# Moving VectorE's statistics scratch and the transposed weights into a PSUM bank, and the decays ahead of the projections

**Profiler page.** One profiled execution on the slowest core, in us unless ns is written; L12 is line 12 of the kernel. 1 busy time (PEld: TensorE's weight loads), 2 busy tenths in 40 slices (PEclk: granted clock), 3 DMA queues, 4 the chain that ended last, 5 costly groups with the idle time before them and its releaser, 6 DMA issues. The chain is left out here.

```text
span 318.7 us, 5339 instructions; the slowest of 8 cores (315.0 to 318.7 us)
## 1 busy us (share of the span) xinstructions
PE 290.8 (91%) x1696; PEld 179.3 (56%) x1696; DVE 283.5 (89%) x441; ACT 220.6 (69%) x409; POOL 166.2 (52%) x191
## 2 busy tenths in 40 slices
PE   5999998999986899989999999999898988987993
PEld 5889985676973555547756544466332334472331
DVE  3878264999999999999999999999999999999863
ACT  4399546664965856876899597468777688855762
POOL 0052734561569694866885595737196673051100
PEclk9999999999999999999999999999999999999588
DMA  6952454004641030231130100122100010000012
GB/s 172 316 163 80 114 147 152 3 25 120 167 125 58 0 99 1 74 96 51 45 110 2 34 27 19 47 64 70 48 22 22 28 40 22 22 22 0 25 52 86
DMA packets 14914, 22.05 MB, mean 69 GB/s; under 512 B 2336, under 2 KB 11552, under 8 KB 14880
## 3 DMA queue, kind: packets, MB, share of 16 engines
q1 hardware_dynamic: 14064, 21.03, 22.5%
q10 hardware_dynamic: 816, 0.60, 0.7%
HBM read 12.00 MB, written 4.82 MB: 53 GB/s over the span
## 5 line engine op out<-in xcount | busy, mean ns | idle before, releaser
L1362 DVE TENSOR_TENSOR_SCAN states<-decay_ps,states,terms 96x448 f32<-96x448 f32 x96 | 103.9, 1126 | 0.8
L1024 PE MATMUL conv_ps<-planes,wmat_hi 128*128 128x196 f16 x576 | 78.7, 250 | 0.6 <-POOL planes L863 0.6
L1024 PE MATMUL conv_ps<-planes,wmat_lo 128*128 128x196 f16 x288 | 71.9, 250 | 0.0
L1372 DVE SCALAR_TENSOR_TENSOR states<-terms,eu,states 96x896 f32<-96x896 f32 x56 | 63.6, 1158 | 0.1
L1024 PEld LDWEIGHTS conv_ps<-planes,wmat_hi 128*128 128x128 f16 x576 | 52.9, 98 | 18.1 <-issue 16.8
L882 POOL TENSOR_TENSOR yfirst<-states 96x448 f32<-96x448 f32 x28 | 32.8, 1181 | 41.1 <-ACT states L772 23.5
L884 POOL TENSOR_TENSOR states<-states 96x448 f32<-96x448 f32 x26 | 33.2, 1278 | 34.6 <-ACT states L772 34.6
L1030 PE MATMUL v_ps<-ring,wg 96*96 96x448 f32 x80 | 41.4, 599 | 2.2 <-DVE terms L1342 1.2
L1030 PE MATMUL k_ps<-ring,wg 96*96 96x448 f32 x88 | 41.2, 550 | 0.6 <-ACT th L764 0.3
L770 ACT ACTIVATE states<-states 96x448 f32<-96x448 f32 x56 | 31.7, 566 | 10.0 <-DVE states L1372 10.0
L863 POOL TENSOR_TENSOR planes<-xwin,planes 128x496 f16<-128x496 f32 (+2 forms) x24 | 28.1, 1175 | 12.0 <-ACT planes L737 11.9
(11 more groups left out here) (141 smaller groups left out, 444.0 us busy)
## 6 DMA issues: line engine op xcount, KB each, us to landing
xpix<-in_pix_dram SPq DMA_DIRECT2D x12, 392.0 KB, 5.7
out_dram<-res SPq DMA_DIRECT2D x28, 168.0 KB, 1.9
ring<-xpix SPq DMA_DIRECT2D x42, 98.0 KB
xwin<-in_win_dram SPq DMA_DIRECT2D x4, 496.0 KB, 4.9
xwin<-in_win_dram SPq DMA_DIRECT2D x4, 480.0 KB, 4.8
xwin<-in_win_dram SPq DMA_DIRECT2D x4, 464.0 KB, 4.6
ring<-xpix ACTq DMA_DIRECT2D x6, 98.0 KB
terms<-in_taps_dram SPq DMA_DIRECT2D x1, 320.0 KB, 8.5
```

The lines of the kernel that those rows point to most:

```text
L1024: last = pe.matmul(conv_ps[t % 2][:, side * PLANE:(side + 1) * PLANE], tap, view[:, bh:bh + BI, bw:bw + BJ], start=(at == 0), stop=(at == ...
L1362: dve.tensor_tensor_scan(state[:, buf(n, g), skip:size], aw.broadcast_to([C, size - skip]), pixels(term, n, g, 1, skip), first, ALU.mult, ...
L1372: dve.scalar_tensor_tensor(both, pixels(terms, n, g, pair=True), eu[:, 0:1], both, ALU.mult, ALU.add).then_inc(s_sums, 1)
```

**Starting point.**

| | before |
|---|---|
| median of 3 runs (lowest to highest) | 320.24 us (320.08 to 322.76) |
| the profiled execution: its time, and the span of its slowest core | 320.5 us, 318.7 us |
| spans of its eight cores | 315.0 to 318.7 us |
| busy over the span: PE, DVE, ACT, POOL | 91%, 89%, 69%, 52% |
| DVE busy from 28 to 34 us | 3.18 of 6.00 us |
| DVE busy from 90 to 280 us | 187.64 of 190.00 us |
| PE busy from 28 to 34 us, and from 90 to 280 us | 6.00 of 6.00 us, 177.56 of 190.00 us |

**Task.**

```python
def _gn(v, G=32, eps=1e-05): ...          # group norm over 3 channels x 56 x 56, no scale or shift
def _L0_conv_ref(x, w3, w5, w7): ...      # depthwise 3x3, 5x5, 7x7, on 32 channels each

def _L1_conv_ref(x, Wk, Wv, Wr, Wo, ln_g, ln_b, w_decay, u):
    B, C, H, W = x.shape
    xs = jnp.transpose(x.reshape(B, C, H * W), (0, 2, 1))
    k, v, r = (jnp.einsum('btc,dc->btd', xs, M) for M in (Wk, Wv, Wr))
    real_w = -jnp.exp(w_decay)
    x_fwd = wkv_scan(real_w, u, k, v)     # a recurrence over the 3136 pixels
    x_bwd = jnp.flip(wkv_scan(real_w, u, jnp.flip(k, 1), jnp.flip(v, 1)), 1)
    h = jax.nn.sigmoid(r) * 0.5 * (x_fwd + x_bwd)
    mu = jnp.mean(h, axis=-1, keepdims=True)
    var = jnp.var(h, axis=-1, keepdims=True)
    h = (h - mu) * jax.lax.rsqrt(var + LN_EPS) * ln_g + ln_b
    out = jnp.einsum('btc,dc->btd', h, Wo)
    ...

x = x + _L0_conv_ref(_gn(x), w3, w5, w7)
x = x + _L1_conv_ref(_gn(x), Wk, Wv, Wr, Wo, ln_g, ln_b, w_decay, u)
```

**Patch.**

`decays.0` moves up on ScalarE's list, to behind `high.0.5`. The tiles `wt`, `bn2` and `worst` lie in the bank `decay_ps`, beside the column `aw`; the chains of the statistics write part of their intermediate values there too. VectorE waits for all three counts of `s_decay` before its first write into the bank: in `projections`, and in `stats2` of the first image. An operation of VectorE reads at most one of its two tensors from that bank, so some values are made twice, in SBUF and in PSUM, and `wabs` is made by two operations.

```diff
--- before.py
+++ after.py
@@ -232,7 +232,7 @@
 ACT_ORDER = """
     spread.0.0-3 scale1.0 scales.0 windows.0.0-3 high.0.0 spread.0.4 windows.0.4 high.0.1 windows.0.5 spread.0.5
     windows.0.6 high.0.2 windows.0.7-9 spread.0.6 windows.0.10 spread.0.7 windows.0.11 high.0.3 scale1.1
-    high.0.4-5 to.0.1 scales.1 to.0.3 windows.1.0-2 high.1.0 to.0.5 decays.0 windows.1.3 high.1.1 to.0.7 to.0.9
+    high.0.4-5 decays.0 to.0.1 scales.1 to.0.3 windows.1.0-2 high.1.0 to.0.5 windows.1.3 high.1.1 to.0.7 to.0.9
     to.0.11 windows.1.4-6 scale2.0 high.1.2 windows.1.7-8 biased.0.0 exp.0.0 high.1.3 biased.0.1 exp.0.1
     windows.1.9 biased.0.2 exp.0.2 windows.1.10 exp.0.3 biased.0.3 windows.1.11 exp.0.4 biased.0.4 invert.0.0
     exp.0.5 biased.0.5 high.1.4 exp.0.6 biased.0.6 gates.0 gate.0.0-1 high.1.5 gate.0.2-6 logs.0 invert.0.1-2
@@ -362,7 +362,6 @@
         wmat = [sb(f"wmat_{part}", [P, N_TAPS // PHASES, CG, PHASES], F16) for part in ("hi", "lo")]
         cst = sb("cst", [P, C_COLS], F32)
         msk = sb("msk", [P, MASK_OFF[3]], F16)
-        wt = sb("wt", [C, 3 * C], F32)
         wg = sb("wg", [C, 2, 3 * C], F32)
         wabs = sb("wabs", [C, 2 * C], F32)
         wol = sb("wol", [C, C], F32)
@@ -385,8 +384,6 @@
         log_var1 = sb("log_var1", [CG, GROUPS], F32)
         scales1 = sb("scales1", [CG, 2 * GROUPS], F32)
         scales1_all = sb("scales1_all", [P, 2, 2 * GROUPS], F32)
-        bn2 = sb("bn2", [P, PAIRS, 6], F32)
-        by_group2 = bn2[:, :, :].rearrange("p t (e s) -> p (t e) s", e=2)
         placed2 = sb("placed2", [P, GROUPS, 2 * PHASES], F32)
         parts2 = sb("parts2", [C, 3 * PHASES], F32)
         mv2 = sb("mv2", [C, 2], F32)
@@ -399,7 +396,6 @@
         norms = sb("norms", [C, NB2], F32)
         kvr_bias = sb("kvr_bias", [C, 2, 3], F32)
         bnd = sb("bnd", [C, 2], F32)
-        worst = sb("worst", [C, 2], F32)
         tick = sb("tick", [C, 1], F32)
         viol = sb("viol", [C, 4], F32)
         flag = sb("flag", [1, 1], I32)
@@ -423,6 +419,15 @@
         k_ps, v_ps = bank("k_ps"), bank("v_ps")
         ln_ps, o_ps, decay_ps, small_ps = bank("ln_ps"), bank("o_ps"), bank("decay_ps"), bank("small_ps")
         aw = decay_ps[0:C, 0:1]
+
+
+        dev1_ps = decay_ps[:, 16:16 + GROUPS]
+        squares2_ps = decay_ps[0:C, 32:32 + NB2]
+        worst = decay_ps[0:C, 48:50]
+        bn2 = decay_ps[:, 64:64 + 6 * PAIRS].rearrange("p (t s) -> p t s", s=6)
+        by_group2 = bn2.rearrange("p t (e s) -> p (t e) s", e=2)
+        wt = decay_ps[0:C, 128:128 + 3 * C]
+        parts2_ps = decay_ps[0:C, 432:432 + 2 * PHASES]
 
         def ln_bank(n, t):
 
@@ -460,7 +465,7 @@
         s_neg1 = sem("s_neg1"); s_log1 = sem("s_log1"); s_shift1 = sem("s_shift1")
         s_spread1 = sem("s_spread1"); s_scales1 = sem("s_scales1")
         s_bn2 = sem("s_bn2"); s_placed = sem("s_placed"); s_parts = sem("s_parts"); s_taken = sem("s_taken")
-        s_squares = sem("s_squares"); s_log2 = sem("s_log2"); s_rsq2 = sem("s_rsq2")
+        s_squares = sem("s_squares"); s_kept = sem("s_kept"); s_log2 = sem("s_log2"); s_rsq2 = sem("s_rsq2")
 
         s_hi = sem("s_hi"); s_lo = sem("s_lo"); s_conv = sem("s_conv"); s_x1 = sem("s_x1")
 
@@ -1212,12 +1217,14 @@
             def projections(_):
 
                 dve.wait_ge(s_tr, 1)
-                dve.tensor_copy(wt[:, :], k_ps[0:C, 0:3 * C]).then_inc(s_wtrans, 1)
+                dve.wait_ge(s_decay, 3)
+                dve.tensor_copy(wt, k_ps[0:C, 0:3 * C]).then_inc(s_wtrans, 1)
                 dve.tensor_scalar(gwo, k_ps[0:C, 3 * C:4 * C], vecs[:, 0:1], None, ALU.mult).then_inc(s_wcopy, 1)
                 dve.tensor_copy(wnat[:, 0:C], k_ps[0:C, 3 * C:4 * C]).then_inc(s_wcopy, 1)
                 dve.wait_ge(s_wtrans, 1)
-                dve.scalar_tensor_tensor(wabs[:, :], wt[:, 0:2 * C], -1.0, wt[:, 0:2 * C],
-                                         ALU.mult, ALU.max).then_inc(s_set, 1)
+                dve.tensor_scalar(wabs[:, :], wt[:, 0:2 * C], -1.0, None, ALU.mult).then_inc(s_wtrans, 1)
+                dve.wait_ge(s_wtrans, 2)
+                dve.tensor_tensor(wabs[:, :], wt[:, 0:2 * C], wabs[:, :], ALU.max).then_inc(s_set, 1)
 
             def output_projection(_):
 
@@ -1245,9 +1252,13 @@
 
                 link = chain(s_link1, a, LINKS1)
                 dve.wait_ge(s_negm1, a.count(1, 1))
-                link(dve.tensor_tensor(dev1[:, :], by_group1[:, :, 1], negm1_ps, ALU.add))
-                link(dve.tensor_tensor(dev1[:, :], dev1[:, :], dev1[:, :], ALU.mult))
-                dve.scalar_tensor_tensor(square_sum1[:, :], dev1[:, :], float(PLANE), by_group1[:, :, 2],
+                dev = dev1[:, :]
+                if a.r > 1:
+                    dve.tensor_tensor(dev1[:, :], by_group1[:, :, 1], negm1_ps, ALU.add)
+                    dev = dev1_ps
+                link(dve.tensor_tensor(dev, by_group1[:, :, 1], negm1_ps, ALU.add))
+                link(dve.tensor_tensor(dev, dev1[:, :], dev, ALU.mult))
+                dve.scalar_tensor_tensor(square_sum1[:, :], dev, float(PLANE), by_group1[:, :, 2],
                                          ALU.mult, ALU.add).then_inc(s_v1, 1)
 
             def add_conv(c, t):
@@ -1264,6 +1275,8 @@
 
                 grp = GROUP_ORDER[2 * t]
                 wait(dve, s_placed, b.count(2))
+                if b.r == 0:
+                    dve.wait_ge(s_decay, 3)
                 dve.wait_ge(s_x1, b.count(PAIRS, t + 1))
                 dve.bn_stats(bn2[:, grp // 2, :], xpix[:, b.half, grp:grp + 2, :].rearrange(
                     "p g n -> p n g")).then_inc(s_bn2, 1)
@@ -1286,7 +1299,8 @@
                 wait(dve, s_norms, b.r)
                 dve.wait_ge(s_parts, b.count(2, 2))
                 dve.tensor_copy(parts2[:, :].rearrange("c (q s) -> c q s", q=PHASES)[:, :, 1:3],
-                                small2[:, 48:48 + 2 * PHASES].rearrange("c (q s) -> c q s", q=PHASES)).then_inc(s_taken, 1)
+                                small2[:, 48:48 + 2 * PHASES].rearrange("c (q s) -> c q s", q=PHASES))
+                dve.tensor_copy(parts2_ps, small2[:, 48:48 + 2 * PHASES]).then_inc(s_taken, 1)
                 dve.wait_ge(s_taken, b.count(1, 2))
                 dve.bn_aggr(mv2[:, :], parts2[:, :]).then_inc(s_mv2, 1)
 
@@ -1297,17 +1311,21 @@
                 dve.wait_ge(s_mean2, b.count(1, 1))
                 dve.tensor_scalar(negm2[:, :], mean, -1.0, None, ALU.mult)
                 link(dve.tensor_tensor(off2[:, :], mv2[:, 0:1], mean, ALU.subtract))
-                dve.scalar_tensor_tensor(sv2[:, :], off2[:, :], off2[:, 0:1], mv2[:, 1:2],
+                dve.tensor_scalar(sv2[:, :], off2[:, :], off2[:, 0:1], mv2[:, 1:2],
                                          ALU.mult, ALU.add).then_inc(s_sv2, 1)
 
             def norms2(b):
 
                 link = chain(s_link2, b, LINKS2, 1)
                 parts = parts2[:, :].rearrange("c (q s) -> c q s", q=PHASES)
-                ss = squares2[:, :]
-                link(dve.tensor_scalar(ss, parts[:, :, 1], negm2[:, 0:1], None, ALU.add))
-                link(dve.tensor_tensor(ss, ss, ss, ALU.mult))
-                dve.scalar_tensor_tensor(ss, ss, float(PLANE), parts[:, :, 2], ALU.mult, ALU.add).then_inc(s_squares, 1)
+                own = parts2_ps.rearrange("c (q s) -> c q s", q=PHASES)
+                ss = squares2_ps
+                dve.tensor_scalar(squares2[:, :], own[:, :, 0], negm2[:, 0:1], None, ALU.add)
+                link(dve.tensor_scalar(ss, own[:, :, 0], negm2[:, 0:1], None, ALU.add))
+                link(dve.tensor_tensor(ss, squares2[:, :], ss, ALU.mult))
+                dve.scalar_tensor_tensor(squares2[:, :], ss, float(PLANE), parts[:, :, 2],
+                                         ALU.mult, ALU.add).then_inc(s_squares, 1)
+                dve.scalar_tensor_tensor(ss, ss, float(PLANE), parts[:, :, 2], ALU.mult, ALU.add).then_inc(s_kept, 1)
 
             def weights2(b):
 
@@ -1316,8 +1334,9 @@
                     dve.wait_ge(s_set, 3)
                 dve.wait_ge(s_rsq2, b.count(1, 1))
                 wait(dve, s_th, b.count(NCH, -NCH))
-                dve.tensor_scalar(wg[:, b.half, :], wt[:, :], rsq2[:, 0:1], None, ALU.mult).then_inc(s_wg, 1)
-                dve.scalar_tensor_tensor(norms[:, :], squares2[:, :], rsq2[:, 0:1], rsq2[:, 1:],
+                dve.tensor_scalar(wg[:, b.half, :], wt, rsq2[:, 0:1], None, ALU.mult).then_inc(s_wg, 1)
+                dve.wait_ge(s_kept, b.count(1, 1))
+                dve.scalar_tensor_tensor(norms[:, :], squares2_ps, rsq2[:, 0:1], rsq2[:, 1:],
                                          ALU.mult, ALU.mult).then_inc(s_norms, 1)
 
             def bias_and_bounds(b):
@@ -1326,7 +1345,11 @@
                 dve.tensor_reduce(bnd[:, :], small2[:, 8:40].rearrange("c (i j) -> c i j", j=16)[:, :, 0:NB2],
                                   AX_X, ALU.max).then_inc(s_bnd, 1)
                 dve.wait_ge(s_bnd, b.count(1, 1))
```

(11 more changed lines are left out.)

**Predicted.** TensorE's first convolution paces the start, then nearly always busy VectorE bounds the kernel. 320.2 + 3.4 (stop) + 0.8 (clock) + 1.0 (small operations) = 325.4, lowered to 324.8 us for absorption; range 321.6 to 328.0.

**Effect.** Change in run time: +1.6%.

| | before | after |
|---|---|---|
| median (lowest to highest), measured side by side | 321.5 us (320.08 to 323.36) | 326.98 us (324.88 to 328.62) |
| ratio, with its 95% interval | | 1.0164 (1.011 to 1.0218) |
| span of the slowest core in the profiled execution | 318.7 us | 323.6 us |
| spans of all eight cores | 315.0 to 318.7 us | 320.3 to 323.6 us |

The changed kernel is about 5.3 us slower (1.64% of 321.5).

A forecast was written before the change was run, and what follows sets the result against it.

The forecast's parts named there:

- VectorE stands for about 7 us, TensorE loses some 3.4 us: First image's start: VectorE waits for the decays before copying `wt`, delaying `add.0.1` and TensorE's pair 3; +3.4 us.
- The stop may cost clock, 0.8 us: TensorE's stop before pair 3 in the start may lower its granted clock afterwards; counted as +0.8 us.
- a fall of the clock in the tail: Tail of the kernel before: after a thinly used stretch the granted clock fell from 1.00 to 0.50.
- Small operations, +1.0 us: VectorE, all images: added operations cost 0.7 us, PSUM saves about 0.4; net +0.3 per image, +1.0 partly hidden.
- Some of the start's loss may be taken up later, -0.6 us: VectorE's later waits may absorb part of the start's loss, lowering the forecast from 325.4 to 324.8 us.
- The sum: Whole kernel: 320.2 + 3.4 + 0.8 + 1.0 = 325.4 us, set at 324.8 for some absorption.
- The strongest one in the forecast: Small operations' excess from GpSimd vanishes for both engines, VectorE's later waits absorb the early stop: 319.5 us; no own chance.

**Why the prediction was right, and which sizes it had wrong.**

**The main cause.** The change makes VectorE wait for the decays before it copies the transposed weights, and ScalarE's list has the decays behind two activations that themselves wait for GpSimd. VectorE stood for 7.28 us (28 to 35 us of the span). It had been half idle there, and half as long a wait cost hardly anything (below). But the operation that frees the convolution's PSUM bank stands behind it in VectorE's list, and TensorE, which sets the pace in that stage, stopped for 3.44 us and then ran 3.4 us at a granted clock of 0.50. With only the earlier place of the decays and this wait put into the kernel before, and every tile left in SBUF, the ratio was 1.0174; the change has 1.0164. With nothing moved and only a wait of 6.4 us at that place in VectorE's list, for ScalarE's last high part, it was 1.0124. With the whole change and the decays moved further ahead, to where VectorE does not wait for them, it was 1.0034.

**Point by point.**

- *VectorE stands for about 7 us, TensorE loses some 3.4 us.* Measured 7.28 and 3.44. With the stop filled by dummy matmuls, so that only the time and no clock was lost, the last operation of the first image's convolution stage (`placed`, the statistics spread out) came 3.57 us later than before.
- *The stop may cost clock, 0.8 us.* This term was mis-sized: it is 1.6 us. The stretch up to that operation, from an early mark on VectorE, is 18.79 us before, 23.97 with the change and 22.36 with the dummy matmuls in the stop, which kept the clock at 1.00. The forecast's only measure was a fall of the clock in the tail, and 0.8 us was a guess at what such a fall costs here. In the changed kernel the stretch is at least 23.92 us and the granted clock from 37.5 to 41 us at most 0.77 on every core, so all eight lost it. With a stop of 2.6 us six of eight did. The Trainium skill, "TensorE: Matmul & The Clock Gate", section "What's actually happening", has TensorE's clock as either full or, when it has been idle, half rate; the trace agrees, with 22 matmuls of one kind in 3.5 us at 0.51 and 43 at 1.00.
- *Small operations, +1.0 us.* Too high. In the first image's chain, where each of them is on the path, they cost 0.38 us between `placed` and the first scan, and in the 215 us behind it nothing (215.54 before, 215.55 after). VectorE is as busy there as before (212.9 and 213.0 us): the added operations were paid for by others that became shorter. The six `placed` operations in it took 3.3 us and take 2.1; the longest took 1.37 us beside a GpSimd operation, and none takes over 0.42 now. A comparison of two values (`worst`) took up to 661 ns and takes 165.
- *Some of the start's loss may be taken up later, -0.6 us.* This step failed: nothing was. The first image's convolution, statistics and projections are one chain up to the first scan, and VectorE is 98.8% busy behind it (187.64 of 190.00 us), which leaves hardly a wait to absorb a delay.
- *The sum.* 324.8 us forecast and 326.98 measured, inside the range. The mechanism was right; that the number came this near is partly luck, as the absorption (0.6 us that did not come) and the small operations (0.6 us too many) cancelled. What is left is the clock, 0.8 us, and the side-by-side median of the kernel before, 321.5 and not 320.24, which is another 1.3 us.

**The rivals.** The strongest one in the forecast, that PSUM scratch would free VectorE and GpSimd from each other and the early stop be absorbed, had a true part: the long `placed` operation did vanish. Over the last three images that saves 1.2 us in `placed` and some 0.5 in `worst`, about as much as the added operations cost; the stop was not absorbed. Moving the decays without any wait also cost something (ratio 1.0096), by a different route: ScalarE's next transfer and the second image's windows came 0.7 and 0.9 us later, GpSimd handed the delay on, and TensorE waited 0.48 us. The medians of the early stretches explain 1.0 of those 3.1 us. In the one traced execution the slowest core lost 2.8 us in these stretches, with its clock at 0.50 from 47 to 50 us; whether the move caused that, and what the other runs lost, is open. Whether the costs of the move and of the wait add up is not shown either: together the ratio was 1.0174, the wait without the move had 1.0124, and with intervals of 0.4 to 0.5% the sum of 1.022 cannot be told from it. With the whole change and the decays just ahead of the two high activations, in a 2.0 us gap of ScalarE, VectorE waited 3.6 us, TensorE 0.3, the stretch was 0.40 us longer than before, and the ratio was 0.9987 (0.9951 to 1.0023).

**What to carry to other kernels.**

When a tile moves next to another engine's data, ask when that engine fills it and put the filling ahead of whatever the engine itself waits for; a wait added to a half idle engine is only free until it reaches the operation that empties a buffer for the busy one. Follow a new wait to the pacing engine and price there, as the stop plus the time at the low clock behind it: here the same wait of VectorE cost 0.4 us of the stage and nothing measurable of the whole at 3.6 us, and 5.2 us and 1.6% at 7.3.

To compare variants that differ by tenths of a microsecond on eight cores, measure a stretch between two marks on every core instead of the slowest core's time. The first stretch here took 18.78 or 18.79 us on all eight cores of the kernel before, while their spans went from 315.0 to 318.7 us.

**What the runs showed of the hardware.**

- A stop of TensorE of the same 2.6 us, at the same place of the same execution, left the clock at 1.00 on two cores and took it to 0.50 for about 3 us on six; a stop of 0.3 us left it alone on all eight cores, and one of 3.44 us took it down on all eight in the changed kernel.
- The `placed` multiply (two inputs, 128 x 256) started at 217.56 us, just behind a GpSimd operation on two SBUF tensors, and took 1.37 us. Its timeline in the kernel before, VectorE and then GpSimd:

```profile
217.56 1.37 DVE L1282 TENSOR_TENSOR placed<-cst,bn 128x256 f32<-128x256 f32 x1
```

```profile
217.51 1.13 POOL L884 TENSOR_TENSOR states<-states 96x448 f32<-96x448 f32 x1
```

  With one input in PSUM no such case was left: 272 to 422 ns over all eight. The Trainium skill, "SBUF — State Buffer", section "Who interferes with whom", says that a VectorE instruction with two SBUF inputs contends with a GpSimd instruction that reads SBUF, and the later one is held until the other is through; the trace agrees, since 217.51 + 1.13 = 218.64 leaves 0.29 us of the 1.37 for the operation itself, which takes 0.41 us where nothing holds it. (The spans of GpSimd in a trace are rough.)
- An operation with a single tensor input went the other way: `wg` (96 x 288, float32, multiplied by a column) took 358 to 365 ns from SBUF and 503 to 514 ns from PSUM. The Trainium skill, "VectorE: DVE Perf Modes", section "Why PSUM operands drop a tier", says that a float32 operand in PSUM is read at the basic rate, as PSUM has one read port for VectorE; the trace agrees, with 0.15 us more per operation.
